# Grouped-query attention of a decoder layer: scores with keys stationary in two column halves, softmax turned in 32x32 blocks on VectorE, output projection one unit later

## The diff under test

The scores are computed with 64 keys of one batch as the stationary operand and the 256 query rows of its 4 heads as the moving one: 8 products a unit, of which even batches go to PSUM partitions 0 to 63 and odd ones to 64 to 127. The keys of the current head lie in a fixed place; a DMA copies the next head's there. TensorE's code:

```diff
+            def move_k(g):
+
+                sp.wait_ge(scores_ready, 4 * g)
+                sp.dma_start(k_now, k_rot[:, bass.ds(g, 1), :].rearrange("p o k -> p (o k)")).then_inc(d_k, 16)
...
+            def scores(u, t):
+
+                if not isinstance(u, int) or u > 0:
+                    pe.wait_ge(o_lo, 4 * u - 2)
+                for bp in range(UB // 2):
+                    pe.wait_ge(rotated, QK_Q + GROUP * u + GROUP)
+                    for par in range(2):
+                        batch = 2 * bp + par
+                        m = pe.matmul(SC[bp // 2][row_half(par), (bp % 2) * 256:(bp % 2 + 1) * 256],
+                                      k_now[:, t * UTOK + batch * S:t * UTOK + (batch + 1) * S],
+                                      q_rot[:, batch, :, :].rearrange("p h q -> p (h q)"), start=True, stop=True)
+                    if bp % 2:
+                        m.then_inc(scores_ready, 1)
...
             def times_v(g, u, t):
                 pe.wait_ge(d_v, 16 * 5 * g + 16 * 5)
-                pe.wait_ge(p_lo, 4 * u + 4)
                 for r in range(2):
-                    banks = (TR, SC)[r]
+                    pe.wait_ge(p_lo, 4 * u + 2 * r + 2)
+                    if r and (not isinstance(u, int) or u > 0):
+                        pe.wait_ge(o_lo, 4 * u)
...
+                                dst = o_bank(u, r, par)[:, cols]
...
             def output_tile(g, u, i):
                 pe.wait_ge(wo_split, GROUP * (g + 1))
-                pe.wait_ge(qk_dve, QK_Q + GROUP * (u + 1) + i + 1)
+                if not isinstance(u, int) or u < LAST - 1:
+                    pe.wait_ge(qk_dve, QK_Q + GROUP * (u + 2) + i + 1)
...
+            def unit(g, u, t, g_out, new_wq=None):
+
+                scores(u, t)
+                for h in range(GROUP):
+                    next_q(u, t, h, new_wq)
+                for i in range(2):
+                    output_tile(g_out, u - 1, i)
+                times_v(g, u, t)
+                for i in range(2, UTILES):
+                    output_tile(g_out, u - 1, i)
...
-            transpose_probs(LAST, 1)
+            scores(LAST, 1)
+            for i in range(UTILES):
+                output_tile(KV_HEADS - 1, LAST - 1, i)
```

```diff
+            def turn_scores(u, j):
+                dve.wait_ge(scores_ready, 2 * u + j + 1)
+                dve.transpose(turned[:, j, :], SC[j][:, :]).then_inc(s_turned, 1)
+
+            def cap_scores(u, t, j):
+                dve.wait_ge(s_turned, 2 * u + j + 1)
+                n = t * UTILES + 2 * j
+                a = turned[:, j, :].rearrange("p (n h k) -> p n h k", n=2, h=GROUP)
+                tt(a, a, cap[:, n:n + 2, :, :].rearrange("p n i k -> p n (i k)").unsqueeze(2)
+                   .broadcast_to([P, 2, GROUP, S]), ALU.min).then_inc(capped, 1)
+
+            def find_max(u, j):
+                dve.wait_ge(capped, 2 * u + j + 1)
+                dve.tensor_reduce(half_max[:, j, :], by_block(turned[:, j, :]), AX.X, ALU.max).then_inc(maxed, 1)
+
+            def join_max(u):
+                dve.wait_ge(maxed, 2 * u + 2)
+                dve.wait_ge(max_moved, u + 1)
+                tt(row_max[:, :, :], half_max[:, :, :], other_max[:, :, :], ALU.max).then_inc(max_full, 1)
+
+            def shift(u, j):
+                dve.wait_ge(max_full, u + 1)
+                tt(by_block(turned[:, j, :]), by_block(turned[:, j, :]), spread(row_max[:, j, :]),
                    ALU.subtract).then_inc(shift_done, 1)
 
...
+            def find_sum(u, j):
+                dve.wait_ge(exp_done, 2 * u + j + 1)
+                dve.tensor_reduce(half_sum[:, j, :], by_block(turned[:, j, :]), AX.X, ALU.add).then_inc(summed, 1)
+
+            def join_sum(u):
+                dve.wait_ge(summed, 2 * u + 2)
+                dve.wait_ge(sum_moved, u + 1)
+                tt(row_sum[:, :, :], half_sum[:, :, :], other_sum[:, :, :], ALU.add).then_inc(sum_full, 1)
+                dve.wait_ge(sum_full, u + 1)
+                dve.reciprocal(row_inv[:, :, :], row_sum[:, :, :]).then_inc(inverted, 1)
+
+            def turn_probs(u, j):
+                dve.wait_ge(probs_ready, 2 * u + j + 1)
+                dve.transpose(probsT[:, j, :], turned[:, j, :]).then_inc(pT_ready, 1)
+
+            def probs_lo(u, r):
 
                 for par in range(2):
-                    dve.wait_ge(p_hi, 4 * u + 2 * hp + par + 1)
-                    lo_part(pT[row_half(1 - par), par, hp, :], SC[hp][row_half(par), :],
-                            pT[row_half(par), par, hp, :]).then_inc(p_lo, 1)
+                    dve.wait_ge(p_hi, 4 * u + 2 * r + par + 1)
+                    lo_part(pT[row_half(1 - par), par, r, :], probsT[row_half(par), r, :],
+                            pT[row_half(par), par, r, :]).then_inc(p_lo, 1)
 
...
+            def q_cos(u, t, h):
+                n, b = QK_Q + GROUP * u + h, h % 2
+                dve.wait_ge(rotated, n - 1)
+                dve.wait_ge(qk_act, n + 1)
+                tt(cos_part[:, b, :], RING[h][:, :], cosT[:, t * UTOK:(t + 1) * UTOK], ALU.mult).then_inc(qk_dve, 1)
+
+            def q_add(u, h):
+                n, b = QK_Q + GROUP * u + h, h % 2
+                dve.wait_ge(qk_dve, n + 1)
+                dve.wait_ge(rope_sin, n - QK_K + 1)
+                tt(q_rot[:, :, h, :], by_batch(cos_part[:, b, :]), by_batch(swapped[:, b, :]), ALU.add).then_inc(rotated, 1)
...
+            def unit(u, t):
+                more = not isinstance(u, int) or u > 0
+                turn_scores(u, 0)
+                turn_scores(u, 1)
+                cap_scores(u, t, 0)
+                cap_scores(u, t, 1)
+                find_max(u, 0)
+                find_max(u, 1)
+                q_cos(u + 1, 1 - t, 0)
+                join_max(u)
+                shift(u, 0)
+                shift(u, 1)
+                if more:
+                    output_lo(u - 1, 1)
+                find_sum(u, 0)
+                find_sum(u, 1)
+                q_add(u + 1, 0)
+                q_cos(u + 1, 1 - t, 1)
+                join_sum(u)
+                q_add(u + 1, 1)
+                q_cos(u + 1, 1 - t, 2)
+                turn_probs(u, 0)
+                turn_probs(u, 1)
                 probs_lo(u, 0)
                 probs_lo(u, 1)
-                rope_q(u + 1, 1 - t, 0)
+                if more:
+                    add_output(u - 1, 1 - t, 0, RING[0])
+                q_add(u + 1, 2)
+                q_cos(u + 1, 1 - t, 3)
+                if more:
+                    add_output(u - 1, 1 - t, 1, RING[1])
+                q_add(u + 1, 3)
                 output_lo(u, 0)
-                output_lo(u, 1)
-                rope_q(u + 1, 1 - t, 1)
-                rope_q(u + 1, 1 - t, 2)
-                rope_q(u + 1, 1 - t, 3)
-
```

ScalarE moves the halves, and its other work is put in another order:

```diff
+            def shift_halves(dst, src):
+
+                for quad in range(P // BLK):
+                    other = quad ^ 1
+                    c = copy(dst[quad * BLK:(quad + 1) * BLK, :, :], src[other * BLK:(other + 1) * BLK, :, :])
+                return c
+
+            def move_max(u):
+                act.wait_ge(maxed, 2 * u + 2)
+                shift_halves(other_max, half_max).then_inc(max_moved, 1)
+
+            def move_sum(u):
+                act.wait_ge(summed, 2 * u + 2)
+                shift_halves(other_sum, half_sum).then_inc(sum_moved, 1)
+
             def exponentials(u):
-                for hp in range(2):
-                    act.wait_ge(shift_done, 2 * u + hp + 1)
-                    act.activation(shifted[:, hp, :], shifted[:, hp, :], ACT.Exp, scale=SCORE_SCALE).then_inc(exp_done, 1)
...
+            def probs_hi(u, r):
+                act.wait_ge(pT_ready, 2 * u + r + 1)
                 for par in range(2):
-                    copy(pT[row_half(par), par, hp, :], SC[hp][row_half(par), :]).then_inc(p_hi, 1)
+                    copy(pT[row_half(par), par, r, :], probsT[row_half(par), r, :]).then_inc(p_hi, 1)
...
                 act.wait_ge(o_filled, 2 * u + r + 1)
+                if r:
+                    act.wait_ge(wo_filled, TILES + UTILES * u)
...
+            def unit(u):
+
+                swap_q(u + 1, 0)
+                move_max(u)
                 exponentials(u)
-                swap_q(u + 1, 0)
+                swap_q(u + 1, 1)
+                move_sum(u)
+                swap_q(u + 1, 2)
+                swap_q(u + 1, 3)
                 probs_hi(u, 0)
                 probs_hi(u, 1)
```

GpSimd takes over the products with the sines and the scaling of the probabilities:

```diff
+            def q_sin(u, t, h):
+                n, b = QK_Q + GROUP * u + h, h % 2
+                pool.wait_ge(qk_act, n + 1)
+                pool.tensor_tensor(swapped[:, b, :], swapped[:, b, :], sinT[:, t * UTOK:(t + 1) * UTOK],
+                                   ALU.mult).then_inc(rope_sin, 1)
+
+            def normalise(u, j):
+                pool.wait_ge(inverted, u + 1)
+                rows = turned[:, j, :].rearrange("p (n k) -> p n k", k=BLK)
+                pool.tensor_tensor(rows, rows, row_inv[:, j, :].unsqueeze(2).broadcast_to([P, ROWS, BLK]),
```

(199 more changed lines are left out.)

28 lines of the change are left out of this document (8 added, 20 removed).

## What the kernel has to compute

```python
q = (query @ Wq).reshape(nb, q_len, H, D).transpose(0, 2, 1, 3)      # H=32, D=128, 16 x 64 tokens
k = (key @ Wk).reshape(nb, q_len, KVH, D).transpose(0, 2, 1, 3)      # KVH=8, key = value = the context
v = (value @ Wv).reshape(nb, q_len, KVH, D).transpose(0, 2, 1, 3)
q = q * cos + _rotate_half(q) * sin
k = k * cos + _rotate_half(k) * sin
k = jnp.repeat(k, GROUPS, axis=1)
v = jnp.repeat(v, GROUPS, axis=1)
scores = jnp.einsum('bhqd,bhkd->bhqk', q, k) / jnp.sqrt(jnp.float32(D))
scores = jnp.where(mask == 0, jnp.float32(-1000000000.0), scores)
attn = jax.nn.softmax(scores, axis=-1)
x = jnp.einsum('bhqk,bhkd->bhqd', attn, v)
x = x.transpose(0, 2, 1, 3).reshape(nb, q_len, H * D)
return x @ Wo
```

## The kernel as it stood

| | before |
|---|---|
| time, median of 3 runs | 638.71 us |
| span of the profiled execution | 637.9 us |
| TensorE matmul busy | 617.0 us (97%) |
| VectorE busy | 512.1 us (80%) |
| ScalarE busy | 268.0 us (42%) |
| GpSimd busy | 138.9 us (22%) |
| TensorE's share of the chain that ended last | 86% |
| in the stretch 200 to 580 us: TensorE busy | 380.0 of 380.0 us |
| in the same stretch: VectorE busy | 313.4 us |

### One profiled run, no edit

How to read it: one execution, slowest core, us unless ns; L and a number is a source line. 1 busy time by engine, 2 the same in 40 slices (tenths; PEclk the granted TensorE clock), 3 DMA queues, 4 the chain that set the end, 5 groups by cost and what they waited for, 6 DMA issues and landing times.

```text
span 637.9 us, 9691 instructions
## 1 busy us (share of the span) xinstructions
PE 617.0 (97%) x3362; PEld 521.3 (82%) x3362; DVE 512.1 (80%) x860; ACT 268.0 (42%) x462; POOL 138.9 (22%) x109
## 2 busy tenths in 40 slices
PE   5989999999999999999999999999999999999897
PEld 5978798987788888888888888888888888888683
DVE  5788777667988798879778887977888797979875
ACT  4443333353545262544435262633535272454311
POOL 0253505113330203033012303210330303031020
PEclk9999999999999999999999999999999999999797
DMA  9871424327500610430061034006101510400003
GB/s 300 281 193 43 149 68 131 93 106 119 195 1 5 162 66 0 100 130 0 0 164 66 0 59 141 30 0 164 66 0 29 135 66 1 99 0 1 1 2 132
DMA packets 48955, 52.57 MB, mean 82 GB/s; under 512 B 6244, under 2 KB 35172, under 8 KB 48936
## 3 DMA queue, kind: packets, MB, share of 16 engines
q1 hardware_dynamic: 48936, 52.32, 28.7%
HBM read 41.83 MB, written 10.49 MB: 82 GB/s over the span
## 4 chain that ended last, share of the span: by engine, by line
PE 86%; DVE 5%; issue 4%; POOL 2%; DMA 2%; ACT 1%; SPq 0%; DVEq 0%; POOLq 0%; ACTq 0%
PE bank L431 22%; PE bank L433 21%; PE bank L432 21%; PE bank L609 8%; PE bank L437 4%; PE bank L632 3%; PE bank L635 2%; PE bank L704 1%; DVE late L979 1%; POOL wide_lo L1393 1%; DMA raw<-in_L_xattn_Wo 1%; DVE raw L1014 1%; POOL rstd L1398 1%; DMA raw<-in_ctx 1%; PE bank L728 1%
## 5 line engine op out<-in xcount | busy, mean ns | idle before, releaser
L1393 POOL TENSOR_TENSOR wide_lo<-raw,wide_hi 128x512 fp32r<-128x512 f32 x64 | 91.8, 1465 | 346.6 <-ACT wide_hi L763 346.6
L431 PE MATMUL bank<-wide_hi,mid_hi 128*128 128x512 f32 x320 | 125.8, 393 | 1.6 <-DVE rope_tmp L979 1.6
L763 ACT ACTIVATE rope_tmp<-bank 64x512 f32<-64x512 f32 x160 | 95.0, 594 | 74.2 <-PE bank L433 46.3
L432 PE MATMUL bank<-wide_lo,mid_hi 128*128 128x512 f32 x320 | 124.9, 390 | 0.0
L433 PE MATMUL bank<-wide_hi,mid_lo 128*128 128x512 f32 x320 | 124.8, 390 | 0.0
L431 PE MATMUL bank<-xnT_hi,wide_hi 128*128 128x512 f32 x256 | 105.9, 414 | 0.3 <-POOL wide_lo L1393 0.3
L433 PE MATMUL bank<-xnT_hi,wide_lo 128*128 128x512 f32 x256 | 100.3, 392 | 0.0
L432 PE MATMUL bank<-xnT_lo,wide_hi 128*128 128x512 f32 x256 | 99.9, 390 | 0.0
L979 DVE TENSOR_TENSOR xacc<-xacc,bank 128x512 f32<-128x512 f32 (+1 forms) x72 | 47.2, 681 | 32.5 <-PE bank L433 32.5
L431 PEld LDWEIGHTS bank<-wide_hi,mid_hi 128*128 128x128 f32 x320 | 60.4, 189 | 14.5 <-DVE rope_tmp L979 2.2
L433 PEld LDWEIGHTS bank<-wide_hi,mid_lo 128*128 128x128 f32 x320 | 60.3, 188 | 12.7
(11 more groups left out here) (120 smaller groups left out, 921.5 us busy)
## 6 DMA issues: line engine op xcount, KB each, us to landing
v_scratch<-soft SPq DMA_DIRECT2D x32, 256.0 KB, 2.7
raw<-in_L_xattn_Wq SPq DMA_DIRECT2D x8, 1024.0 KB, 8.0
late<-v_scratch SPq DMA_DIRECT2D x32, 256.0 KB, 5.2
raw<-in_L_xattn_Wo SPq DMA_DIRECT2D x8, 1024.0 KB, 5.4
late<-v_scratch SPq DMA_DIRECT2D x8, 512.0 KB, 6.5
raw<-in_ctx SPq DMA_DIRECT2D x8, 256.0 KB, 4.6
q_mem<-in_L_xattn_Wv SPq DMA_DIRECT2D x4, 512.0 KB, 5.8
q_mem<-in_L_xattn_Wk SPq DMA_DIRECT2D x4, 512.0 KB, 6.3
```

Source lines behind the costliest of these rows:

```text
L431: pe.matmul(dst, lhs[0], rhs[0], start=first, stop=False)
L432: pe.matmul(dst, lhs[0], rhs[1], start=False, stop=False)
L763: return act.activation(dst, src, ACT.Copy)
L1393: return pool.tensor_tensor(dst_lo, value, hi.bitcast(F32), ALU.subtract)
```

## Expected

TensorE was taken to bound the attention loop. With overlap, 41 us saved less 8 at the ends and about 19 of waits gave 625 us; without, 637 us; likeliest 630 us, 614 to 646 eight times in ten.

## Measured

Change in run time: +7.2%.

The kernel became slower: 683.41 us after (median of 4 runs, 682.68 to 686.93) against 638.83 us before (4 runs as well, one more than stood behind the 638.71 us above). The ratio is 1.072, with a 95% interval of 1.069 to 1.074.

What follows compares the result with a forecast made beforehand.

Steps and rivals of the forecast that it cites:

- What TensorE saves: Attention loop on TensorE: transposes removed and scores in 8 products; 41 us saved with overlap, 14 us without.
- the transposes: Attention loop: removing two blocks of four transposes saves 0.9 us a unit, 14 us over 16 units.
- the two column halves overlap: Scores block: if its halves run at once, about 1.8 us in place of 3.5, another 27 us; about equally likely.
- the wait before the product with V: Attention loop: TensorE waits for the longer softmax chain 0.5 to 2 us a unit, 8 to 25 us in all.
- The cover: Between scores and product with V: four query projections and two output tiles fill TensorE for about 16.4 us.
- The chain: Softmax steps from the scores to the product with V, with added turns and exchanges: 16 to 19 us.
- The sum of the waits: TensorE's waits over all units: 8 to 25 us; about 19 us taken with overlap, 4 us without.
- The two ends: First and last unit lack output tiles to cover the chain: 4 us lost in each, 8 us together.
- The strongest way to slower: No scores overlap, VectorE slowed by GpSimd throughout, TensorE waiting 2 us in most units: about 655 us.

## Review

### Why the prediction was wrong

The forecast was faster, 630 us, with 614 to 646 as its range; measured were 683.41 us.

The main cause of the loss is that four steps of VectorE, the low parts of the probabilities (what each keeps beyond its rounded high part), for which TensorE waits before the product with V, now take both inputs from SBUF while GpSimd works beside them: 4.1 to 6.1 us for four in place of 2.85. With only the turned probabilities put back in PSUM, and GpSimd's work left whole, the four took 2.85 us and the kernel 627.62 us, 1.9% faster than before the change. With GpSimd's products with the sines and its splits of the weights cut to one column in place of that, it took 610.82 us and TensorE had no idle time in the loop.

The Trainium skill, SBUF — State Buffer, section "Who interferes with whom", has the rule for it: "A DVE instruction with two SBUF inputs contends with a GpSimd instruction that reads SBUF". The trace agrees: these steps took 1.24 us in the mean with two SBUF inputs, and 0.69 us with one of them in PSUM, under the same GpSimd work.

Point by point:

- What TensorE saves was right. The sum had 0.9 us a unit for the transposes, and 1.7 us for the scores if the two column halves overlap. The scores block went from 3.5 to 1.9 us, and a unit without waits (with GpSimd's work cut) took 26.07 us against 28.53 us before: 2.46 us saved where 2.6 were forecast. Overlap was given even odds, so this saving was allowed for rather than foreseen.
- The step that failed is the wait before the product with V, "0.5 to 2 us a unit, 8 to 25 us in all". TensorE waited 2.8 us a unit, 44.1 us in all, the 6.9 us of the first unit among them. The cover, TensorE's work between the scores and that product, was right: 16.5 us where 16.4 were forecast. The chain was forecast at 16 to 19 us. The product with V comes in two halves, and for the first the chain was right: its low parts were ready 17.8 us after the scores in even units and 18.3 us in odd ones, and TensorE waited 1.3 and 1.8 us. The second half's were ready after 21.2 us in even units, where GpSimd goes on to the weights beside them, and there TensorE waited 2.2 us more; in odd units it waited 0.3 us at most. With GpSimd's work cut they were ready after 15.6 and 17.0 us, so the chain without GpSimd would have fitted. The prediction said that GpSimd slows VectorE and had the row for it, but did not ask which steps are exposed to it. It names the split, that is, the high and the low parts, as the chain's last step and gives it no price of its own, though the change takes its operand out of PSUM.
- The sum of the waits was also too narrow by the prediction's own numbers: 2 us in each of 16 units are 32 us and not 25, and a chain of 19 us over a cover of 16.4 us waits 2.6 us, 42 us in all.
- The clock was left out of the sum. In the 12 units from 216.61 to 587.28 us, the mean granted clock was 0.89 to 0.90 in four, 0.94 to 0.95 in six and 1.00 in two; after the second wait of one unit it stood at 0.50 from 362 to 368 us, so that the output tiles behind that wait ran at 1.2 GHz. Filling the waits with products that nobody reads brought the clock to 1.00 in all these units and gave 17.0 us back without moving any useful work.
- The two ends were forecast at 8 us. The span outside 13 units of the loop went from 267.0 us (637.9 less 370.9) to 283.6 us (681.5 less 13 units of 30.61 us, the mean of units 1 to 14), 16.6 us more. The first unit waited 5.6 us for its low parts, and the last 4.8 us for the weights of its output. With GpSimd's work cut the ends cost 3.0 us, and with the probabilities in PSUM 10.2 us, so most of the excess hangs on GpSimd's work; how it divides between the slow steps, the late weights and the clock was not tried.
- The strongest way to slower that the prediction gave named GpSimd, but tied it to scores that do not overlap, and put waits of 2 us in most units at 655 us. The scores overlapped, and it was slower still, because the waits were longer and the clock followed them.

In sum, per unit of the steady part: 2.5 us saved in products, 2.8 us lost in idle time, 1.6 us lost to the lower clock (30.89 less the 29.29 us with the waits filled), and 0.4 us left over: 28.53 - 2.46 + 2.8 + 1.6 + 0.4 = 30.9 us. Most of what is left over may belong to the waits: across one of them TensorE's products started at 356.81 and 358.54 us, 1.73 us apart in place of 0.23, so 1.50 us were lost where 1.34 count as idle. With about two waits a unit that is some 0.3 us, an estimate from these starts.

### What to carry to other kernels

When a change moves an operand of a VectorE step from PSUM to SBUF and gives GpSimd more work at once, price that step beside a busy GpSimd: here it went from 0.69 to 1.24 us in the mean. When the saving makes TensorE catch up with a chain, compare the chain with its cover step by step, for each part of the product that waits on it, and count the lower clock behind each wait as well as the wait. An idea can be right and lose by one placement: the same change with the turned probabilities in PSUM was 1.9% faster than the kernel before.

### What the runs showed of the hardware that was not expected

The two column halves of the array run at once here in full precision, as far as the records show. In the scores block at 371.48 us the records of 256 columns start in pairs, each about 0.38 us long, a new pair every 0.22 us, and all 16 are done in 1.9 us; no run put the halves one behind the other for comparison:

```profile
L630 PE MATMUL bank<-q_mem,k_rot x16: 379/379/430, 371.5 to 373.0; 128*64 128x256 f32 x16
```

(Shortest, median and longest in ns; first and last start in us.)

Waits of the same length did not always cost clock. These are the scores and waits of an odd unit and of a later odd one, after the change:

```profile
249.01 1.95 PE L630 MATMUL bank<-q_mem,k_rot 128*64 128x256 f32 x16
269.32 0.73 PE L651 MATMUL bank<-late 128*128 128x256 f32 x4 [1.83 <-DVE late L1011]
270.76 0.74 PE L651 MATMUL bank<-late 128*128 128x256 f32 x4 [0.27 <-DVE late L1011]
277.55 1.95 PE L630 MATMUL bank<-q_mem,k_rot 128*64 128x256 f32 x16
...
371.48 1.95 PE L630 MATMUL bank<-q_mem,k_rot 128*64 128x256 f32 x16
391.79 1.09 PE L651 MATMUL bank<-late 128*128 128x256 f32 x4 [1.82 <-DVE late L1011]
393.54 1.23 PE L651 MATMUL bank<-late 128*128 128x256 f32 x4
402.65 1.95 PE L630 MATMUL bank<-q_mem,k_rot 128*64 128x256 f32 x16
```

The first unit took 28.54 us with waits of 1.83 and 0.27 us and a granted clock of 1.00; the second took 31.17 us with one wait of 1.82 us and a mean clock of 0.89, with slower products from the wait on (1.09 us for four in place of 0.73). What decides between the two was not tried.
